# A first matrix made in two halves, seven of its rows on ScalarE, three weights loaded later, one shared tile in another stage, and another order at the last routed row

## What was changed

VectorE makes the first matrix half by half, rows 0 to 4 before the second half and rows 12 to 15 behind it; ScalarE makes rows 5 to 11. TensorE starts the first product after the first half, has the second count after block 3, and runs 56 products without use before the first product and 20 behind it. Three zeroings instead of two go with each of the first matrix loads, so that all eight are issued one turn earlier; `sw13`, `sw2` and `wgnn` are loaded behind them. Five shared tiles instead of six stand ahead of the expert loop and five instead of four behind it. In the last layer ScalarE copies the second tile's input ahead of the first activation and takes the root at the last row ahead of the second one; the other tile numbers are spread after expert tile 7 instead of after tile 5.

```diff
-        CONSTS = 11
+        CONSTS = 8
+        BY_ACT = range(5, 12)
@@ sync
-            for dst, src in ((gate_sb, gate), (sw13_sb, sw13), (sw2_sb, sw2), (wc_sb, wgnn), (wsaT_sb, wsaT), ...
+            for dst, src in ((gate_sb, gate), (wsaT_sb, wsaT), ...
@@ next_adj
                 if c < 4:
-                    zero_rows(2 * c)
-                    zero_rows(2 * c + 1)
+                    for b in range(3 * c, min(3 * c + 3, E0 // 8)):
+                        zero_rows(b)
+                    if c == 3:
+                        for dst, src in ((sw13_sb, sw13), (sw2_sb, sw2), (wc_sb, wgnn)):
+                            sp.dma_start(dst, src).then_inc(s["late_in"], 16)
@@ scalar
             mask_adj(1, 0, 1)
-            sqrt_count(1, 1, False)
+            act.wait_ge(s["nb0_ready"], 1)
+            for t in BY_ACT:
+                if t == BY_ACT[2]:
+                    sqrt_count(1, 1, False)
+                act.activation(rowsP[:, t, 0:D], xs[:, t, :], ACT.Identity, scale=rstd[:, t:t + 1], bias=nb0[:, t:t + 1]).then_inc(s["ln0_act_done"], 1)
...
             tanh_o(last, last % 2)
+            copy_x1(1, 1, False)
             relu_h(0, 0, False)
-            copy_x1(1, 1, False)
+            sqrt_row(2 * NT + last, last)
             relu_h(1, 1, False)
-            sqrt_row(2 * NT + last, last)
             copy_x1(2, 0, True)
@@ vector
+            def first_head(h):
+                n = slice(h * N // 2, (h + 1) * N // 2)
+                v = lambda a: a[:, n].rearrange("p (t i) -> p t i", i=P)
+                dve.wait_ge(s["nrm_ready"], 1)
+                return dve.scalar_tensor_tensor(out=v(inc_buf[:, 0, :]), in0=nrm[:, 0, :].unsqueeze(1).to_broadcast([P, NT // 2, P]), scalar=1.0,
+                                                in1=v(adj4[0]), op0=ALU.max, op1=ALU.mult)
+            def first_inc(h):
+                n = slice(h * N // 2, (h + 1) * N // 2)
+                return dve.scalar_tensor_tensor(out=inc_buf[:, 0, n], in0=adj4[0][:, n], scalar=0.0, in1=inc_buf[:, 0, n], op0=ALU.is_gt, op1=ALU.add)
+            link(first_head(0))
+            first_inc(0).then_inc(s["inc_half_ready"], 1)
             dve.wait_ge(s["rstd_ready"], 1)
             link(dve.reciprocal(rstd[:, :], rstd[:, :]))
-            heads(0, 0, False)
-            for t in range(NT):
+            dve.scalar_tensor_tensor(out=nb0[:, :], in0=mv[:, :, 0], scalar=-1.0, in1=rstd[:, :], op0=ALU.mult, op1=ALU.mult).then_inc(s["nb0_ready"], 1)
+            for t in range(0, BY_ACT[0]):
+                normalise(rowsP[:, t, 0:D], t).then_inc(s["ln0_done"], 1)
+            first_head(1).then_inc(s["head_ready"], 1)
+            dve.wait_ge(s["head_ready"], 1)
+            first_inc(1).then_inc(s["inc_ready"], 1)
+            for t in range(BY_ACT[-1] + 1, NT):
                 normalise(rowsP[:, t, 0:D], t).then_inc(s["ln0_done"], 1)
             heads(1, 1, False)
...
-            expert_step1(4, 4, 0)
+            for t in range(4, 7):
+                expert_step1(t, t, 0)
             other_rows()
@@ tensor, first_product
-                pe.wait_ge(s["inc_ready"], 1)
+                pe.wait_ge(s["inc_half_ready"], 1)
                 for j in range(NT):
+                    if j == NT // 4:
+                        count(1, 1, False)
                     if j == NT // 2:
-                        count(1, 1, False)
-                    pe.wait_ge(s["ln0_done"], j + 1)
+                        pe.wait_ge(s["inc_ready"], 1)
+                    if j in BY_ACT:
+                        pe.wait_ge(s["ln0_act_done"], j - BY_ACT[0] + 1)
+                    else:
+                        pe.wait_ge(s["ln0_done"], j + 1 if j < BY_ACT[0] else j + 1 - len(BY_ACT))
...
+            for j in range(56):
+                pe.matmul(bank[6][:, 0:P], ones_b[:, :], ones_b[:, :], start=True, stop=True)
             first_product()
+            for j in range(20):
+                pe.matmul(bank[6][:, 0:P], ones_b[:, :], ones_b[:, :], start=True, stop=True)
             count(2, 0, True)
...
             rank(NT - 3, NT - 3)
+            pe.wait_ge(s["late_in"], 48)
             shared_hidden(0, 0, bank[0], 4)
...
             shared_hidden(4, 4, bank[0], 4)
             shared_down(2, 0, bank[4], 2)
-            shared_hidden(5, 5, bank[1], 4)
             shared_down(3, 1, bank[5], 2)
...
-            for n in range(12, 15):
-                shared_hidden(n, n, late[n - 12], 4)
-            shared_down(12, 0, bank[0], 2)
-            shared_hidden(15, 15, late[3], 4)
-            shared_down(13, 1, bank[1], 2)
-            shared_down(14, 0, bank[4], 2)
-            shared_down(15, 1, bank[5], 2)
+            for n in range(11, 14):
+                shared_hidden(n, n, late[n - 11], 4)
+            shared_down(11, 1, bank[0], 2)
+            shared_hidden(14, 14, late[3], 4)
+            shared_down(12, 0, bank[1], 2)
+            shared_hidden(15, 15, late[0], 4)
+            shared_down(13, 1, bank[4], 2)
+            shared_down(14, 0, bank[5], 2)
+            shared_down(15, 1, bank[0], 4)
...
             down1(4, 0)
-            pe.wait_ge(s["tiles_ready"], 2)
-            spread_tiles(bank[7], 3)
...
-            sweep(pe, expert_step1, 6, NA - 1, NA - 1 + (T1 - NA) // V * V, T1 + 1, V)
+            for t in range(6, 8):
+                expert_step1(t, t, 0)
+            pe.wait_ge(s["tiles_ready"], 2)
+            spread_tiles(bank[7], 3)
+            sweep(pe, expert_step1, 8, NA - 1, NA - 1 + (T1 - NA) // V * V, T1 + 1, V)
```

More of the change, by code:

```diff
@@ L199, in build @@
         mv = sb("mv", [P, NT, 2])
+        nb0 = sb("nb0", [P, NT])
         rstd = sb("rstd", [P, NT])
@@ L256, in build @@
         bank += [banks67[:, 0:512], banks67[:, 512:1024]]
-        names = """b2_in b2_cut_ready b2_stored b2_rows_zero b2_rows_in sign_ready ln0_done y_scaled y_stats_done
+        names = """b2_in b2_cut_ready b2_stored b2_rows_zero b2_rows_in sign_ready ln0_done y_scaled y_stats_done late_in inc_half_ready nb0_ready ln0_act_done
             zeros_ready x0_zeroed const_in consts mask_ready count_done nrm_ready head_ready inc_ready prod_done x1_done vector_link pool_link
@@ L304, in _ @@
             sp.dma_start(b2_flat[:, :], b2.rearrange("e d -> (e d)").rearrange("(p c) -> p c", p=P)).then_inc(s["b2_in"], 16)
-            for dst, src in ((gate_sb[:, :, :], gate), (sw13_sb[:, :, :], sw13), (sw2_sb[:, :, :], sw2),
-                             (wc_sb[:, :, 0:2 * D], wgnn),
-                             (wsaT_sb[:, :, :], wsaT), (acol_sb[:, :, :], acol), (wab_sb[:, :, :], wab),
+            for dst, src in ((gate_sb[:, :, :], gate), (wsaT_sb[:, :, :], wsaT), (acol_sb[:, :, :], acol), (wab_sb[:, :, :], wab),
                              (bab_sb[:, :], bab.partition_broadcast(P)), (bgcn_sb[:, :], bgcn.partition_broadcast(P)),
@@ L327, in next_adj @@
                 if c < 4:
-                    zero_rows(2 * c)
-                    zero_rows(2 * c + 1)
+                    for b in range(3 * c, min(3 * c + 3, E0 // 8)):
+                        zero_rows(b)
+                    if c == 3:
+                        for dst, src in ((sw13_sb[:, :, :], sw13), (sw2_sb[:, :, :], sw2), (wc_sb[:, :, 0:2 * D], wgnn)):
+                            sp.dma_start(dst, src).then_inc(s["late_in"], 16)
                 else:
@@ L676, in _ @@
             second_row(NT - 1, NT - 1)
-            for n in range(6):
+            for n in range(5):
                 shared_tanh(n, bank[n % 4], n % 2, 2)
@@ L698, in expert_step0 @@
                 if c == V + 1:
-                    shared_tanh(6 + i, bank[6], 0, 1)
+                    shared_tanh(5 + i, bank[6], 0, 1)
             sweep(act, expert_step0, -1, V - 1, E0 - V - 1, E0, V)
@@ L711, in _ @@
             if_more(act, over_i[0:1, 0:1], overflow_functions)
-            for n in range(12, 16):
-                shared_tanh(n, late[n - 12], n % 2, 2)
+            for n in range(11, 16):
+                shared_tanh(n, late[(n - 11) % 4], n % 2, 2)
             act.activation(rsl[:, 0:1], eps_sb[:, 0:1], ACT.Sqrt)
@@ L1027, in _ @@
             shared_add(3, 3, bank[5])
-            shared_gate(5, bank[1], 1, 2)
             dve.wait_ge(s["counts_done"], 1)
@@ L1035, in _ @@
             shared_add(4, 4, bank[4])
-            shared_add(5, 5, bank[5])
             dve.wait_ge(s["scores_exp_ready"], 1)
@@ L1064, in expert_step0 @@
                 if c == V + 2:
-                    shared_gate(6 + i, bank[6], 0, 1)
+                    shared_gate(5 + i, bank[6], 0, 1)
                 if within(t - 1, E0):
@@ L1068, in expert_step0 @@
                 if c == V + 6:
-                    shared_add(6 + i, 6 + i, bank[7])
+                    shared_add(5 + i, 5 + i, bank[7])
             sweep(dve, expert_step0, 0, V + 1, E0 - V + 1, E0 + 1, V, own, V + 1)
@@ L1146, in scales @@
                                          op0=ALU.mult, op1=ALU.mult).then_inc(s["nbias_ready"], 1)
[L1148 to L1153, removed]
```

(39 more changed lines are left out.)

## What the kernel has to compute

```python
x = x + gnn0(layernorm(x), adj)          # inc = adj + head; head: the mask adj > 0, divided by the root of its row's count
                                         # (inc @ rows) / sum(inc)
x = x + ffn0(layernorm(x))               # 64 experts, top 2, plus a shared FFN: silu(x sw1) * (x sw3) @ sw2
x = x + gnn1(layernorm(x), adj, adj)     # attention over neighbours, and a gated adj @ x product
x = x + ffn1(layernorm(x))               # 8 experts, top 2, a layer norm on every expert's output
```

## Baseline

| quantity | before |
|---|---|
| time, median of 3 | 707.48 us |
| profiled execution: its time, its span | 705.49 us, 703.7 us |
| TensorE matmul busy | 643.0 us (91%) |
| VectorE, ScalarE, GpSimd busy | 490.1, 329.8, 333.8 us |
| TensorE in 0 to 20 us of the span | busy 1.92 us |
| in 20 to 30 us | 9.76 of 10 |
| in 42 to 164 us (first stage's loop) | 120.93 of 122 |
| in 183 to 297 us (64 experts) | 112.55 of 114 |
| in 297 to 322 us (shared tiles 12 to 15, pairs back) | 20.52 of 25, granted clock 0.86 |
| in 384 to 584 us (attention) | 200 of 200 |
| in 584 to 633 us | 40.67 of 49 |
| in 633 to 703.7 us | 47.77 of 70.7 |
| DMA moved | 131.64 MB, mean 187 GB/s |

### Its profile

How to read it: one execution, slowest core, us unless ns; L and a number is a source line. 1 busy time by engine, 2 the same in 40 slices (tenths; PEclk the granted TensorE clock), 3 DMA queues, 4 the chain that set the end, 5 groups by cost and what they waited for, 6 DMA issues and landing times.

```text
span 703.7 us, 15092 instructions
## 1 busy us (share of the span) xinstructions
PE 643.0 (91%) x3917; PEld 563.4 (80%) x3918; DVE 490.1 (70%) x1338; ACT 329.8 (47%) x691; POOL 333.8 (47%) x514
## 2 busy tenths in 40 slices
PE   1899999999999999979999999999999997799970
PEld 0788888888899999868888888888888886688850
DVE  5788888876555455577488777677786754566678
ACT  5566555412233333237725343443344427487760
POOL 2004888885266566700000355554575426555550
PEclk9999999999999999989999999999999999999995
DMA  9999888992499999582082123222232016344247
GB/s 337 310 277 331 291 262 275 393 379 74 140 321 318 299 300 313 161 285 80 12 307 102 61 76 119 91 90 76 75 122 87 30 46 203 107 116 121 95 159 248
DMA packets 61020, 131.64 MB, mean 187 GB/s; under 512 B 9283, under 2 KB 39255, under 8 KB 54566
## 3 DMA queue, kind: packets, MB, share of 16 engines
q1 hardware_dynamic: 48694, 107.88, 47.2%
q0 software_dynamic: 8016, 16.83, 6.8%
q10 hardware_dynamic: 4256, 6.29, 2.6%
HBM read 88.76 MB, written 45.22 MB: 190 GB/s over the span
## 4 chain that ended last, share of the span: by engine, by line
PE 74%; DVE 13%; issue 5%; POOL 3%; ACT 2%; DMA 1%; DVEq 0%; SPq 0%; ACTq 0%; POOLq 0%
PE bank L1643 14%; PE bank L1638 13%; PE bank L1540 8%; PE bank L1401 8%; PE bank L1701 5%; PE bank L1559 4%; PE bank L1712 3%; PE bank L1534 3%; PE bank L1609 2%; PE bank L1611 2%; PE banks L1474 2%; DVE inc_buf L884 2%; PE bank L1474 2%; DVE xs L1373 2%; POOL pick_k L480 1%
## 5 line engine op out<-in xcount | busy, mean ns | idle before, releaser
L469 POOL COPY mx<-mxr 128x2 f32 (+1 forms) x29 | 27.7, 955 | 219.1 <-DVE ixr L929 218.9
L1643 PE MATMUL bank<-rowsP,inc_buf 128*128 128x257 f32 x512 | 116.5, 380 | 0.0
L1638 PE MATMUL bank<-rowsQ,adj_buf 128*128 128x258 f32 x512 | 115.0, 382 | 0.0
L1401 PE MATMUL bank<-rowsP,inc_buf 128*128 128x257 f32 x480 | 110.6, 382 | 0.0
L1638 PEld LDWEIGHTS bank<-rowsQ,adj_buf 128*128 128x128 f32 x512 | 95.5, 189 | 14.0
L1643 PEld LDWEIGHTS bank<-rowsP,inc_buf 128*128 128x128 f32 x512 | 95.6, 189 | 13.7 <-issue 0.2
L1401 PEld LDWEIGHTS bank<-rowsP,inc_buf 128*128 128x128 f32 x480 | 88.7, 190 | 11.6
L494 POOL DMA_INDIRECT x_dram<-xio,slot x64 | 67.0, 1047 | 29.5 <-issue 22.0
L522 POOL DMA_INDIRECT pairs_dram<-slbc,idx_t x64 | 60.1, 940 | 43.8 <-DVE slbc L1059 29.4
L576 POOL DMA_INDIRECT pairs_dram<-slbc,idx_t x39 | 39.5, 1012 | 31.8 <-DMA pairs_dram<-slbc,idx_t 16.1
L755 ACT ACTIVATE negs<-negs 128x2048 f32<-128x2048 f32 x16 | 30.6, 1911 | 39.0 <-DVE negs L1254 39.0
(11 more groups left out here) (248 smaller groups left out, 1381.7 us busy)
## 6 DMA issues: line engine op xcount, KB each, us to landing
adj_buf<-in_adjb SPq DMA_DIRECT2D x24, 1024.0 KB, 5.1
x_dram<-rowsQ SPq DMA_DIRECT2D x16, 1028.0 KB
wm<-in_moe SPq DMA_DIRECT2D x32, 384.0 KB
w_sb<-in_moe SPq DMA_DIRECT2D x32, 384.0 KB, 5.0
w_sb<-in_adjb SPq DMA_DIRECT2D x8, 1024.0 KB, 7.5
x_dram<-rowsQ SPq DMA_DIRECT2D x8, 771.0 KB, 12.5
xio<-x_dram SPq DMA_DIRECT2D x64, 96.4 KB, 3.4
adj_buf<-x_dram SPq DMA_DIRECT2D x39, 128.5 KB, 2.1
```

The lines of the kernel that those rows point to most:

```text
L1401: last = pe.matmul(bank[2 + half][:, 0:D + 1], inc_buf[:, half, j * P:(j + 1) * P], rowsP[:, j, 0:D + 1], start=(j == 0), stop=(j == NT - 1))
L1638: last = pe.matmul(bank[2 + half][:, 0:DA], adj_buf[:, half, j * P:(j + 1) * P], rowsQ[:, j, 0:DA], start=(j == 0), stop=(j == NT - 1))
L1643: last = pe.matmul(bank[half][:, 0:D + 1], inc_buf[:, half, j * P:(j + 1) * P], rowsP[:, j, 0:D + 1], start=(j == 0), stop=(j == NT - 1))
```

## A guess before measuring

TensorE was taken to bound the kernel nearly throughout, so savings count where it idles. Start 4.0, shared tile 0, earlier root 1.4 and later spreading 3.2 sum to 8.6 us: 699 us forecast, range 695.5 to 703.5.

## Timing with the edit

Change in run time: -0.49%.

The changed kernel takes 702.9 us (median of 4 runs, 702.27 to 703.5) against 707.2 us before (4 runs, 706.62 to 707.77). The ratio is 0.9951 with a 95% interval of 0.9936 to 0.9967, which is 2.3 to 4.5 us, with 3.5 us as its centre; the two medians differ by 4.3 us. The forecast was 8.6 us. The profiled execution took 703.41 us with a span of 701.6 us; before these were 705.49 and 703.7, so the two traces differ by 2.1 us only, and what follows splits those 2.1.

A forecast was written before the change was run, and what follows sets the result against it.

The forecast's parts named there:

- the earlier start: First stage: the first matrix made half by half lets the first product begin near 17.8 us, not 20.2; 4.0 us.
- the new order in the last layer: Last layer: root at the last row moved ahead, 1.4 us, and tile numbers spread after two expert tiles, 3.2 us.
- TensorE is full in the loop behind, so about 4.0 us should remain: First stage: ScalarE's third mask can start near 22.4 us instead of 26.64, and about 4.0 us of that lasts.
- I expect the masks to absorb that: Transfer queue, first stage: three zeroings instead of two ahead of the next matrices were expected to cost nothing.
- the way to a slower kernel: Three-fold zeroing delays matrices some 5 us in each of two turns, moved shared tile brings nothing: 712 us; slower 0.04.
- The shared tile: One shared tile moved behind the expert loop: 2.66 us leave one stretch and return in another, 0 in sum.
- the earlier root: Last layer: root at the last routed row, moved ahead, brings TensorE's next products about 1.4 us forward.
- the later spreading of the tile numbers: Last layer: the spreading product held TensorE 3.98 us; two expert tiles now go first, 3.2 us.

## Afterwards

### Why the prediction was right about the direction and wrong about the size

The kernel became faster, as forecast, but by 3.5 us (ratio 0.9951; the medians differ by 4.3 us) where 8.6 us had been forecast. The main cause: the first 65 us of the kernel are bound by transfers, so that the earlier start, credited with 4.0 us, ran into waits for them, and in the traces its lead of 3.6 us was gone at the end of the first stage. The second cause: the new order in the last layer, credited with 4.6 us, brought 2.0 us in the traces.

With a third of the zeroing left out and nothing else altered, the changed kernel took 700.22 us and the kernel before 706.52 us. That is 6.3 us between them. In the traces of the two, 4.2 us of it lie in the first stage (its last product at 159.7 us in place of 163.9), which is what the forecast had put on the start, and 2.4 in the last layer. Against the kernel before with all of its zeroing (708.78 us on that chip) the difference is 8.6 us, but that this is the forecast's number is chance: 2.3 us of it come from the zeroing left out.

- The forecast put 4.0 us on the start. The start itself did what was forecast: the second product of the stage began at 28.7 us in place of 32.3, with 26.2 us forecast as the end of the first one and about 25.7 traced (the 24 last instructions began at 20.24 and took 5.43). The step that failed is "TensorE is full in the loop behind, so about 4.0 us should remain". A full TensorE doesn't say that it will stay full when its work comes earlier: its inputs were just in time. The DMA engines' busy share stood at 0.90 to 1.07 in every stretch of ten us of the kernel before from 10 to 70 us.
- The sentence that failed with it is "I expect the masks to absorb that", said of three zeroings instead of two ahead of the next matrices. ScalarE waited 3.56 us for matrix 6 and 3.82 us for matrix 7, and the last product of the stage began at 162.7 us as before. The mechanism had been named as the way to a slower kernel, at some 5 us in each of two turns; it took the lead of 3.6 us in all. The triple zeroing is not to blame by itself: with two a turn the first scatter waited 7.88 us for the zeroing where it had waited 4.26, and the stage ended at 163.8 us. It seems that the bytes ahead of tile 8 decide, in whatever order they stand.
- The Trainium skill, on the page DMA: Bandwidth & Descriptors, section Queues, rings and completion order, says that each DMA engine takes descriptors in the order of its ring. By that rule the trace agrees: the load of matrix 7, issued at 45.18 us behind eight zeroings, held up its mask until 62.30 us, while before the change the same load, issued at 46.07 us behind six, delayed no mask.
- With the new start alone the kernel was 2.2 us faster (ratio 0.9969, 0.9954 to 0.9983). That part isn't zero in the timed runs although the two profiled executions of before and after end the stage at the same time. A likely reason is that the kernel before is itself held up in some executions: in two traces with the old start the stage ended at 166.0 us, not 162.7, and its 26 timed runs on the chip of those traces lay between 706.97 and 711.45 us. The profiled execution of before, 705.49 us, was faster than all of its timed ones. Which executions go which way was not settled.
- The shared tile was forecast at zero, 2.66 us out and in again. The traces show a lead of 2.7 us at the first expert product and none at the first weighted addition of the pairs. This step was right by the traces; the move was not tried alone.
- The last layer was forecast at 1.4 us for the earlier root and 3.2 us for the later spreading of the tile numbers. Together they brought 2.0 us in the traces (104.6 us to 102.6 from the last attention product to the last sweep), and 2.6 us alone in timed runs (ratio 0.9963, 0.9944 to 0.9982). The earlier root did bring the products behind it 1.4 us forward, relative to the last attention product; behind the next wait 0.6 us of that were left, for TensorE then waited 1.71 us for GpSimd's count where it had waited 1.04. The spreading is the term that was mis-sized: moved alone it left that stretch at 104.7 us by its trace, where three traces without the move had 104.6, 104.7 and 105.2; its timed runs (ratio 0.9977, 0.9956 to 0.9999) don't settle it. The wait of 3.98 us ahead of it became one of 2.8 to 3.0 us ahead of the down product of expert tile 6, which needs VectorE's result. The forecast named that wait, but gave it no time, nor the products behind it, 1.80 us where 1.03 is usual. With the spreading moved, the earlier root took the stretch from 104.7 to 102.6 us; the root alone was not tried, so how the 2.0 us divide between the two stays open.

### What to carry to other kernels

A stage in which the matmul engine is full may still be bound twice. Before crediting an earlier start, add up the bytes in the queue up to each later wait, and look at the DMA share of each stretch; here it stood at about one up to 70 us, and the start moved the waits and little else. To tell which of two limits holds, take bytes away from both kernels and see whether the lead comes back: here 6.3 us between them, against 3.5 with all the bytes (4.3 by the medians). And when a wait is got out of the way by doing other work first, look for the next thing that work needs from the engine that was late.

### What the runs showed of the hardware that was not expected

- The issue on SyncE of the 1 MB loads of tiles 6 and 7 took 0.36 us each in the kernel before and 4.9 to 5.1 us in the changed one, where eight zeroings of 0.79 MB stood close together with the loads. What SyncE had to issue next came that much later. That a full queue held it up is inferred from those lengths.
- In the kernel with only the last layer's order changed, TensorE waited 1.70 us between short products in the first stage, and its clock was lower for part of what followed: the granted clock of 70 to 80 us was 0.83 there and 1.00 in the kernel before, and sixteen products took 5.40 us instead of 3.64. Behind the waits of 1.15 and 1.47 us in the changed kernel sixteen products took 3.64 us each time. The Trainium skill, on the page TensorE: Matmul & The Clock Gate, section Part 1: The HAM clock gate, gives the two levels as 1.2 and 2.4 GHz; the traces agree, with 2.08 us for a group of eight products that takes 1.06 at full clock, behind the spreading moved alone. So the wait of 1.70 us cost about as much again in slow products (1.76 us) as in idle time.
- The 56 products without use in front of the first product took 4.43 us in all. Their median of 220 ns is that of the twenty behind the first product (219), and the longest took 315, so that most ran at full clock. The first product's sixteen blocks then took 7.4 us of TensorE's time (1.98 and 5.43) against 9.0 before (5.34 and 3.69).
